# Fifth and sixth x pair split by ScalarE and VectorE instead of ScalarE and GpSimd

**Profiler page.** One profiled execution on the slowest core, in us unless ns is written; L12 is line 12 of the kernel. 1 busy time (PEld: TensorE's weight loads), 2 busy tenths in 40 slices (PEclk: granted clock), 3 DMA queues, 4 the chain that ended last, 5 costly groups with the idle time before them and its releaser, 6 DMA issues.

```text
span 157.2 us, 2817 instructions; the slowest of 8 cores (156.1 to 157.2 us)
## 1 busy us (share of the span) xinstructions
PE 147.8 (94%) x1059; PEld 107.6 (68%) x1059; DVE 133.9 (85%) x230; ACT 113.6 (72%) x145; POOL 74.3 (47%) x54
## 2 busy tenths in 40 slices
PE   7979999999999899999999999999999999999960
PEld 7769897555544455599999989899855555564430
DVE  1288859899999999989969999999999999972872
ACT  4058989669997999999988788988699493121042
POOL 1058985963245677777771454398000006600121
PEclk9999999999999999999999999999999999999997
DMA  3999999999999963431660997440040000000014
GB/s 97 239 298 328 310 314 336 321 334 343 310 324 326 295 208 93 124 113 20 198 184 3 189 293 205 140 128 5 4 131 2 2 0 0 4 0 0 2 67 150
DMA packets 8077, 25.31 MB, mean 161 GB/s; under 512 B 896, under 2 KB 1024, under 8 KB 7936
## 3 DMA queue, kind: packets, MB, share of 16 engines
q1 hardware_dynamic: 8016, 25.11, 51.8%
q10 hardware_dynamic: 48, 0.03, 0.1%
HBM read 24.29 MB, written 0.85 MB: 160 GB/s over the span
## 4 chain that ended last, share of the span: by engine, by line
PE 53%; DVE 25%; DMA 7%; issue 6%; ACT 3%; SPq 2%; POOL 2%; POOLq 0%; DVEq 0%; ACTq 0%
PE ps L1102 9%; PE ps L1103 9%; PE ps L1104 9%; DMA S<-WgT 7%; PE ps L1069 6%; PE ps L1065 6%; PE ps L1066 6%; PE ps L1190 5%; DVE ps L743 4%; DVE stats L618 3%; PE ps L1026 3%; DVE S L798 2%; DVE S L751 2%; DVE ps L765 2%; DVE S L792 2%
## 5 line engine op out<-in xcount | busy, mean ns | idle before, releaser
L1102 PE MATMUL ps<-S,V 128*128 128x208 f16 (+1 forms) x152 | 43.3, 285 | 0.4 <-DVE S L798 0.4
L1104 PE MATMUL ps<-S,V 128*128 128x208 f16 (+1 forms) x152 | 43.2, 284 | 0.0
L1103 PE MATMUL ps<-S,V 128*128 128x208 f16 (+1 forms) x152 | 43.2, 284 | 0.0
L1065 PE MATMUL ps<-qs,xs 128*128 128x416 f16 (+1 forms) x136 | 40.6, 299 | 0.8 <-POOL xs L398 0.5
L1069 PE MATMUL ps<-qs,xs 128*128 128x416 f16 (+1 forms) x136 | 40.6, 299 | 0.3 <-DVE qs L654 0.3
L1066 PE MATMUL ps<-qs,xs 128*128 128x416 f16 (+1 forms) x136 | 40.6, 298 | 0.0
L398 POOL TENSOR_TENSOR xs<-V,xs 128x1024 f16<-128x1024 f32 x12 | 25.6, 2136 | 15.8 <-ACT xs L446 15.8
L407 POOL TENSOR_TENSOR V<-v,V 128x1024 f16<-128x1024 f32 x8 | 17.3, 2167 | 14.9 <-ACT V L468 14.9
L1102 PEld LDWEIGHTS ps<-S,V 128*128 128x128 f16 x152 | 14.9, 98 | 5.9 <-DVE S L798 1.5
L1065 PEld LDWEIGHTS ps<-qs,xs 128*128 128x128 f16 x136 | 13.3, 98 | 7.0 <-POOL xs L398 1.4
L1069 PEld LDWEIGHTS ps<-qs,xs 128*128 128x128 f16 x136 | 13.3, 98 | 6.9 <-DVE qs L654 1.6
(11 more groups left out here) (115 smaller groups left out, 258.9 us busy)
## 6 DMA issues: line engine op xcount, KB each, us to landing
v<-x_nat SPq DMA_DIRECT2D x13, 512.0 KB, 4.9
adj_t<-adjT SPq DMA_DIRECT2D x13, 416.0 KB, 8.9
V<-xT SPq DMA_DIRECT2D x7, 512.0 KB, 15.0
V<-xT SPq DMA_DIRECT2D x3, 1024.0 KB, 20.2
S<-fq SPq DMA_DIRECT2D x4, 465.0 KB, 7.4
S<-WgT SPq DMA_DIRECT2D x4, 256.0 KB, 10.1
W_n<-W SPq DMA_DIRECT2D x1, 1024.0 KB, 20.3
xs<-x_rows SPq DMA_DIRECT2D x3, 256.0 KB, 3.1
```

Source lines behind the costliest of these rows:

```text
L1065: nc.tensor.matmul(dst[:, j, :], x_hi, q_high, start=(k == 0), stop=False)
L1102: nc.tensor.matmul(dst, x_hi, w_hi, start=(t == 0 and lo == 0), stop=False)
L1103: nc.tensor.matmul(dst, x_hi, w_lo, start=False, stop=False)
L1104: last = nc.tensor.matmul(dst, x_lo, w_hi, start=False, stop=(t == T - 1))
```

**Timings so far.**

| what | value |
|---|---|
| time, median of 2 runs | 160.02 us (159.08 to 160.96) |
| profiled execution, time | 159.02 us |
| profiled execution, span of the slowest core | 157.2 us |
| TensorE busy | 147.8 us (94%) |
| VectorE busy | 133.9 us (85%) |
| ScalarE busy | 113.6 us (72%) |
| GpSimd busy | 74.3 us (47%) |

**Computes.**

```python
f = x @ Wf + bf
g = x @ Wg + bg
e = relu(f @ g.T)
scores = where(adj > 0, e, -9e15)
attention = softmax(scores, axis=1)
x = layernorm(x + attention @ (x @ W + bW))
```

**Modification.** Pairs 4 and 5 are split as pair 0 was: one ScalarE operation scales and rounds x to the first half, and one VectorE operation multiplies x by the scale again and subtracts the first half. Before, ScalarE scaled x in place, a second ScalarE operation rounded it, and GpSimd subtracted. The two VectorE operations stand behind the masks of units 1 and 2, ahead of the reduction for the fourth group's peak. ScalarE's two sums of squares stand behind the roundings of pairs 4 and 5, and the second sign behind the first sum.

```diff
+    VECTOR_PAIRS = (0, 4, 5)
...
         def x_split_of(pair):
-            return (xs_lo, pair) if pair else (xs_lo_first, 1)
+            by_vector = len([p for p in VECTOR_PAIRS if p <= pair])
+            return (xs_lo_first, by_vector) if pair in VECTOR_PAIRS else (xs_lo, pair + 1 - by_vector)
...
-            for pair in range(1, NPAIR):
+            for pair in [p for p in range(NPAIR) if p not in VECTOR_PAIRS]:
                 pool.wait_ge(xs_hi, pair + 1)
...
+            def x_high_only(pair):
+                act.wait_ge(x_scaled, group_of(pair) + 1)
+                tiles = slice(2 * pair, 2 * pair + 2)
+                nc.scalar.activation(xs[:, tiles, 0, :], x_all[:, tiles, :], ACT.Copy,
+                                     scale=col(sX[group_of(pair)])).then_inc(xs_hi, 1)
...
             x_split(3)
             edge_sign(1)
+            x_high_only(4)
             x_bound(ACT_PIECES)
-            x_split(4)
             edge_sign(2)
+            x_high_only(5)
             x_bound(ACT_PIECES + 1)
-            x_split(5)
             edge_sign(3)
             edge_sign(4)
...
-            def x_low_first():
-                dve.wait_ge(x_scaled, 1)
-                dve.wait_ge(xs_hi, 1)
-                nc.vector.scalar_tensor_tensor(xs[:, 0:2, 1, :], x_all[:, 0:2, :], col(sX[0]), xs[:, 0:2, 0, :],
-                                               ALU.mult, ALU.subtract).then_inc(xs_lo_first, 1)
+            def x_low(pair):
+                dve.wait_ge(xs_hi, pair + 1)
+                tiles = slice(2 * pair, 2 * pair + 2)
+                nc.vector.scalar_tensor_tensor(xs[:, tiles, 1, :], x_all[:, tiles, :], col(sX[group_of(pair)]),
+                                               xs[:, tiles, 0, :], ALU.mult, ALU.subtract).then_inc(xs_lo_first, 1)
...
                 mask(u)
+                if u in (1, 2):
+                    x_low(u + 3)
                 if u == 2:
                     x_peak(3)
                 if u in (1, 2):
```

More of the change, by code:

```diff
@@ L443, in x_high @@
             def x_high(pair):
-                act.wait_ge(xs_scaled, pair)
+                act.wait_ge(xs_scaled, len([p for p in range(pair + 1) if p not in VECTOR_PAIRS]))
                 tiles = slice(2 * pair, 2 * pair + 2)
                 nc.scalar.copy(xs[:, tiles, 0, :], x_all[:, tiles, :]).then_inc(xs_hi, 1)
+            def x_high_only(pair):
[3 more added lines that the diff above has]
+                                     scale=col(sX[group_of(pair)])).then_inc(xs_hi, 1)
             def x_split(pair):
@@ L524, in _ @@
                 nc.scalar.activation(fbg[:, k, :], f32[:, k, :], ACT.Copy, scale=neg_bg[:, k:k + 1]).then_inc(fbg_parts, 1)
-            act.wait_ge(x_scaled, 1)
-            nc.scalar.activation(xs[:, 0:2, 0, :], x_all[:, 0:2, :], ACT.Copy, scale=col(sX[0])).then_inc(xs_hi, 1)
+            x_high_only(0)
             x_scale(1)
@@ L722, in _ @@
             dve.wait_ge(q_scaled, 1)
-            x_low_first()
+            x_low(0)
             assert XGROUPS[1] == (2, 3)
```

**After the run.** Slower: a run takes 1.8% more time than it did.

| | kernel before | kernel after |
|---|---|---|
| time, median | 159.19 us (10 runs) | 162.26 us (11 runs) |
| ratio, 95% interval | | 1.018 (1.015 to 1.022) |
| profiled execution, time | 159.02 us | 161.91 us |
| profiled execution, span of the slowest core | 157.2 us | 160.1 us |
| VectorE busy | 133.9 us | 136.4 us |

The kernel is 1.8% slower, by 3.07 us. Some executions of any of these kernels ran longer, at a lower granted clock on one or both halves of the chip: the ratios leave them out, and with them go one of 180.52 us among the experiments and the last two experiments whole, on a chip where the kernel before took 167.42 us.

The account below looks back on a forecast made before the run. TensorE and VectorE were taken as both full where the change acts; 2.4 us of VectorE delay, the saved 0.26 us swallowed, added to 159.02 or 160.02 us gave 161.8 us, 8 times in 10 between 160.4 and 163.1 us.

Parts of the forecast that it names:

- Direction and main cause: Two VectorE operations queued ahead of the last group's peak delay it; TensorE stands still from about 46.8 to 49.7 us.
- The size of that term: At the last group's peak on VectorE: 2 x 1.21 = 2.42 us later, from 46.98 to about 49.5 us.
- Nothing won back later: After 55 us TensorE is busy 5.00 us in every 5.00, so what is lost before is not won back.
- the relief of ScalarE and GpSimd: Pairs 4 and 5 lose GpSimd subtractions and ScalarE casts; the 0.52 us wait at 44.95 us goes, saving about 0.26 us.
- the longer wait: TensorE's wait for the peak before its transpose, about 46.8 to 49.7 us, which swallows the saved 0.26 us.
- the two times on hand: Starting times of the kernel before: 159.02 us from the profiled execution and 160.02 us from the timed runs.

Follow-up runs that it names:

- one of 180.52 us among the experiments: One execution of the kernel after with VectorE's operation for pair 5 moved behind the peak's reduction; median 161.01 us without it, 161.29 us with it.
- the last two experiments: The kernel after unchanged, and the kernel after with 12 added matmuls in the wait, side by side: 166.75 and 169.07 us, kernel before 167.42 us.
- the four kernels measured beside them: Kernel after without its two VectorE operations 158.46 us; before plus two reductions 161.94; after plus 12 matmuls 161.37; after with pair 5's operation behind the peak 161.01.

**Why the prediction was right, and where it was short.**

**Direction and main cause: right.** The change gave VectorE two operations of about 1.2 us each, queued ahead of the reduction that makes the last group's peak ready, and VectorE had no gap there. TensorE transposes that peak between two tiles, so it stood still for 2.71 us. This is the main cause of the slower time. With the two operations taken out, and the rest of the change kept, the kernel took 158.46 us against 158.99 us of the kernel before. With two reductions of about 1.1 us each put at their places in the kernel before, and nothing else changed, it took 161.94 us.

**The size of that term: right.** It was forecast as 2 x 1.21 = 2.42 us, from the first pair's operation. Counted from the start of that operation, the transpose came 2.38 us later than before on every core. When the second operation was moved behind the peak, the kernel still took 161.01 us: the wait split into 1.52 and 1.01 us, because unit 5 needs the result of a longer stretch of VectorE's queue than the transpose does.

**Nothing won back later: right.** From the first matmul of unit 6 to the end, every core of the profiled executions took 102.4 to 102.7 us, before, after, and in the four kernels measured beside them. So a delay up to unit 6 reached the end whole.

**A term that was left out: 0.30 us won behind the transpose.** The forecast gave the relief of ScalarE and GpSimd 0.26 us, for a wait of TensorE for GpSimd's half of pair 4, and let the longer wait swallow it. That was right. But unit 6 also began 0.30 us sooner behind the transpose, 7.15 instead of 7.45 us, on the cores whose clock stayed. ScalarE began to scale pair 6 0.25 us after the operation that completes the scale had begun, and 0.54 us after it in the kernel before; unit 6 waits for the chain that starts there. The kernels with ScalarE's new order all show 0.25 us, with TensorE's clock high or low, and the two with the old order 0.54 us, so it goes with the new order. Its cause stays open. VectorE's 2.38 us less this makes 2.08 us, which is what the spans of the cores show when TensorE's clock was held up by 12 thrown-away matmuls in the wait: 158.45 us on average, against 156.37 us of the kernel before.

**A term that was left out: the clock behind the wait.** The forecast was 2.4 us of loss; measured were 3.07 us. The forecast had TensorE go on at full speed after standing still. On three of the profiled execution's eight cores the granted clock fell from 1.00 to 0.50, that is from 2.4 to 1.2 GHz, between 0.2 and 1.4 us after TensorE had resumed, for 3 to 3.5 us. The matmul steps went from 0.175 to 0.35 us, eight to ten times. Ten such steps cost 10 x 0.17 = 1.7 us, of which 0.7 us came back, because the later wait for pair 6 vanished: unit 6 began 8.14 us after the transpose on core 4, and 7.15 us on core 0, whose clock stayed. On cores 1 and 4 the sum is 2.38 less 0.30 plus 0.99 us, 3.07 us; that the time grew by just as much is chance, as it also holds the cores' different starts. The Trainium skill, in "TensorE: Matmul & The Clock Gate", section "Part 1: The HAM clock gate", gives the gate two states, half and full rate, set by how busy the engine has been; on the two states the trace agrees, with 0.50 and 1.00.

The metric is the slowest of eight cores, so it often suffices that one falls. A mean clock under 0.99 is a sign of the fall, though not a sure one (3 of 80 spans have it in the kernel with the two operations taken out). In 12 executions of the kernel after, the 51 core spans with this sign average 159.8 us, the 45 others 158.8 us, and the slowest core was one of the 51 in 11 executions. With the two reductions in the kernel before, the fall costs only 0.70 us up to unit 6, and there the spans show no difference: 18 with the sign and 14 without average 159.1 us each. Why is not shown; in the profiled one of these executions the cores reached the transpose up to 2.2 us apart, which is more than the fall cost. So it is shown that the clock fell behind a wait of this length, and that it delayed unit 6 by 0.99 us on a core that it hit in the one kernel and by 0.70 us in the other. Its share of the metric, some 0.7 to 0.9 us, is only borne out: 162.26 us against 161.37 us with TensorE kept at work, or 3.07 against 2.38 us above the kernel before that was measured beside each, with overlapping intervals (ratios 1.015 to 1.022 and 1.010 to 1.020).

**What was luck.** The forecast time of 161.8 us lies 0.5 us from the measured 162.26 us, although its sum of 2.4 us misses 0.7 us: it was added to a start of about 159.4 us, between the two times on hand, and the kernel before measured 159.19 us. And of the two terms left out, one took 0.30 us off where the other put more on, so that a part of the error cancelled.

**What to carry to other kernels.**

Before moving work to an engine, look in its timeline for the gap it would fill, and at what stands behind it in the queue: here 2.4 us of work put ahead of a small reduction held up every engine that waited for that reduction's result. Relieving engines that did not set the pace (2 ScalarE casts, 2 GpSimd subtractions) paid 0.3%, and burdening the one that did cost the whole of its duration. When a forecast has TensorE stand still for as long as here (2.3 and 2.7 us), price the matmuls behind the wait at the lower clock too, for the slowest of the cores; two shorter waits, or throwaway matmuls, left the clock alone here. And count from one event to the next on each core, not only the times of the metric: the cores' different starts hid what these stretches show to 0.02 us.

**What the runs showed of the hardware that was not expected.**

Behind one and the same wait (2.71 or 2.72 us on all eight cores) the granted clock fell on some cores and stayed at 1.00 on others in the same execution: in the kernel after on 3 of 8, with two reductions in the kernel before and a wait of about 2.3 us on 4 of 8. With waits of 1.52 and 1.01 us, or of 0.61 us, no core's clock fell in the profiled executions.

The fall came at different times behind the same wait: in the kernel after at once on core 7, whose first matmul behind the transpose already had a step of 0.34 us at 49.18 us, and 1.2 and 1.4 us behind the transpose on cores 1 and 4. It lasted about as long on all three, and unit 6 began 8.00, 8.14 and 8.14 us after the transpose.
